# Two products of the attention swap places: values times output weight, and the denominators

**Profiler page.** How to read it: one execution, slowest core, us unless ns; L and a number is a source line. 1 busy time by engine, 2 the same in 40 slices (tenths; PEclk the granted TensorE clock), 3 DMA queues, 4 the chain that set the end, 5 groups by cost and what they waited for, 6 DMA issues and landing times.

```text
span 834.9 us, 10839 instructions
## 1 busy us (share of the span) xinstructions
PE 796.8 (95%) x3995; PEld 637.2 (76%) x3995; DVE 540.1 (65%) x741; ACT 250.0 (30%) x487; POOL 143.9 (17%) x95
## 2 busy tenths in 40 slices
PE   4999999999999999999999999997599999999997
PEld 3988757848477777577867878897498888888886
DVE  5877999989999999994978445078541111511112
ACT  4254223325411013024034432142532321432311
POOL 2011001120100000000400530031343430443400
PEclk9999999998999999999999999999599999999999
DMA  7533869796898787712043110000243120322001
GB/s 247 215 51 47 230 226 348 248 289 180 234 299 293 251 273 224 247 36 101 1 160 104 51 50 1 1 2 1 100 153 101 51 102 0 108 94 101 0 0 61
DMA packets 64211, 110.21 MB, mean 132 GB/s; under 512 B 6815, under 2 KB 16412, under 8 KB 64172
## 3 DMA queue, kind: packets, MB, share of 16 engines
q1 hardware_dynamic: 54476, 96.71, 34.4%
q0 software_dynamic: 6912, 7.70, 5.6%
q10 hardware_dynamic: 2784, 5.27, 1.7%
HBM read 105.81 MB, written 1.28 MB: 128 GB/s over the span
## 4 chain that ended last, share of the span: by engine, by line
PE 91%; DVE 4%; issue 2%; POOL 1%; ACT 1%; DVEq 1%; POOLq 0%
PE bank L1337 55%; PE bank L1779 13%; PE bank L1405 5%; PE bank L1551 4%; PE bank L1570 3%; PE bank L1563 2%; PE bank L1544 2%; PE bank L1658 2%; PE bank L1344 1%; PE bank L1453 1%; DVE slot L1014 1%; ACT slot L594 0%; DVE tmp L927 0%; PE bank L1536 0%; DVE slot L944 0%
## 5 line engine op out<-in xcount | busy, mean ns | idle before, releaser
L1031 DVE SCALAR_TENSOR_TENSOR weights<-weights,att 128x2048 f32<-128x2048 f32 x116 | 263.5, 2346 | 1.0 <-DVE weights L1031 0.5
L1318 DVE CAST hid_hi<-slot 128x626 fp32r<-128x626 f32 x32 | 17.4, 544 | 160.1 <-ACT slot L868 160.1
L1337 PE MATMUL bank<-half,ew_hi 128*128 128x314 f32 (+1 forms) x512 | 113.2, 310 | 2.2 <-POOL ew_lo L563 2.2
L1337 PE MATMUL bank<-AT,slot 125*128 125x312 f32 (+1 forms) x400 | 105.8, 426 | 0.0
L1337 PEld LDWEIGHTS bank<-AT,slot 125*128 125x128 f32 x400 | 75.6, 189 | 30.4 <-issue 1.3
L563 POOL TENSOR_TENSOR ew_lo<-weights,ew_hi 128x1024 fp32r<-128x1024 f32 x28 | 69.2, 2492 | 133.8 <-ACT ew_hi L850 133.8
L1337 PEld LDWEIGHTS bank<-half,ew_hi 128*128 128x128 f32 x512 | 87.8, 191 | 5.6 <-issue 2.9
L1337 PE MATMUL bank<-weights,slot 128*125 128x512 f32 (+5 forms) x306 | 86.0, 445 | 0.7 <-ACT slot L749 0.7
L868 ACT ACTIVATE slot<-bank,eb_now 128x312 f32<-128x312 f32 x64 | 33.3, 522 | 155.9 <-PE bank L1337 155.9
L1337 PE MATMUL bank<-half,ew_lo 128*128 128x312 f32 (+1 forms) x256 | 79.1, 309 | 0.0
L1337 PEld LDWEIGHTS bank<-weights,slot 128*125 128x125 f32 (+2 forms) x306 | 51.4, 201 | 30.3 <-issue 26.7
(11 more groups left out here) (290 smaller groups left out, 1127.2 us busy)
## 6 DMA issues: line engine op xcount, KB each, us to landing
weights<-in_L_gnn_basis SPq DMA_DIRECT2D x60, 1024.0 KB, 5.5
weights<-in_L_ffn_W SPq DMA_DIRECT2D x32, 512.0 KB, 4.4
weights<-in_L_mix_kqv_w SPq DMA_DIRECT2D x1, 3072.0 KB, 10.2
weights<-in_w_qkvT SPq DMA_DIRECT2D x3, 1024.0 KB, 5.3
slot<-slot POOLq DMA_DIRECT2D x10, 250.0 KB, 5.8
weights<-in_L_mix_mlp_w ACTq DMA_DIRECT2D x2, 1024.0 KB, 14.7
weights<-in_L_gnn_root ACTq DMA_DIRECT2D x2, 1024.0 KB, 8.7
slot<-in_row_mlp_b POOLq DMA_DIRECT2D x1, 1250.0 KB, 26.1
```

The source lines that it names most:

```text
L1031: ins = dve.scalar_tensor_tensor(wrel[layer][r], wmat(at), att[:, layer, r, b:b + 1], wrel[layer][r], ALU.mult, ALU.add)
L1318: dve.tensor_copy(hid_hi[:, f % 4, :], hid[:, f % 4, :]).then_inc(S("hid_high"), 1)
L1337: ins = pe.matmul(out, a, b, start=i == 0, stop=i == len(pairs) - 1)
```

**Starting point.**

| what | value |
|---|---|
| median of three runs | 837.09 us (834.49 to 837.97) |
| profiled execution, its time | 836.74 us |
| its span in the profile | 834.9 us |
| TensorE (PE) busy | 796.8 us, 95% |
| VectorE (DVE) busy | 540.1 us, 65% |
| ScalarE (ACT) busy | 250.0 us, 30% |
| TensorE in the chain that ended last | 91% |
| granted TensorE clock, 168 to 170 us and 172 to 174 us | 0.70 and 0.95 |

**Task.**

```python
# layer 0, attention branch: T = 625 tokens, 512 features, M = 256
kp, qp = prm_exp(k, w), prm_exp(q, w)                       # 625 x 256
D = jnp.einsum('btm,bm->bt', qp, jnp.sum(kp, axis=1))[..., None]   # denominators, 625
kptv = jnp.einsum('btn,btm->bnm', v, kp)                    # 512 x 256
y = jnp.einsum('btm,bnm->btn', qp, kptv) / (D + EPS_ATTN)
y = v + (y @ proj_w + proj_b)
h2 = layernorm(y, n2_g, n2_b)
h2 = gelu(h2 @ mlp_w1 + mlp_b1) @ mlp_w2 + mlp_b2
# layer 0, graph branch
w = jnp.einsum('rb,bio->rio', att, basis)                   # 2 x 512 x 512 from 30 bases
```

**Patch.** On TensorE, `pv` is issued straight after the transposes of the queries' features, and `D` behind it, ahead of `proj`. The waits move with their products, and the list that hands out PSUM banks and semaphore counts is reordered alike. The programs of the other engines stay as they are.

```diff
-              ("ks", 1), ("kptvA", 1), ("xdq", 1), ("kptvB", 1), ("qpT", 5), ("D", 1), ("pv", 2), ("proj", 5),
+              ("ks", 1), ("kptvA", 1), ("xdq", 1), ("kptvB", 1), ("qpT", 5), ("pv", 2), ("D", 1), ("proj", 5),
...
-            bk = claim(pe, "D")
-            pe.wait_ge(S("act_read"), READ0["ks"] + 1)
-            pe.wait_ge(S("act_read"), READ0["qpT"] + 5)
-            for j in range(TT):
-                ins = group(bk[0:P, j:j + 1], [(qpT[:, c, P * j:P * j + P], ksum[:, c:c + 1]) for c in range(2)])
-            ins.then_inc(S("psum_full"), 1)
             pe.wait_ge(S("act_read"), READ0["kptvB"] + 1)
             pe.wait_ge(S("projw_in"), 16)
             for c in range(2):
                 bk = claim(pe, "pv", c)
                 group(bk[:, :], [(vtkp[:, k, 128 * c:128 * c + 128], proj_w[:, k, :]) for k in range(KT)]).then_inc(S("psum_full"), 1)
+            bk = claim(pe, "D")
+            pe.wait_ge(S("act_read"), READ0["ks"] + 1)
+            pe.wait_ge(S("act_read"), READ0["qpT"] + 5)
+            for j in range(TT):
+                ins = group(bk[0:P, j:j + 1], [(qpT[:, c, P * j:P * j + P], ksum[:, c:c + 1]) for c in range(2)])
+            ins.then_inc(S("psum_full"), 1)
             pe.wait_ge(S("act_read"), READ0["pv"] + 2)
             rows_out("proj", qpT, pv, k_in=2)
```

More of the change, by code:

```diff
@@ L1467, in _ @@
                 ins.then_inc(S("psum_full"), 1)
+            pe.wait_ge(S("act_read"), READ0["kptvB"] + 1)
+            pe.wait_ge(S("projw_in"), 16)
+            for c in range(2):
+                bk = claim(pe, "pv", c)
+                group(bk[:, :], [(vtkp[:, k, 128 * c:128 * c + 128], proj_w[:, k, :]) for k in range(KT)]).then_inc(S("psum_full"), 1)
             bk = claim(pe, "D")
@@ L1474, in _ @@
             ins.then_inc(S("psum_full"), 1)
[L1475 to L1479, removed]
             pe.wait_ge(S("act_read"), READ0["pv"] + 2)
```

**After the run.** Run time went up by 0.88%.

The changed kernel took 844.04 us (842.95 to 845.14, four runs) against 836.36 us for the kernel before: a ratio of 1.0088, 95% interval [1.0062, 1.0114]. It is slower by about 7.7 us. A second measurement beside other runs of the kernel before gave 843.57 against 835.23 us, 1.0087 [1.0061, 1.0113]. The times are medians; a ratio is the one on record for all the runs and can differ a little from the quotient of the two medians.

A forecast was written before the change was run, and what follows sets the result against it. TensorE was taken to set the end, working almost without a gap behind this stretch. The gates' product starting 3.6 us later plus 1.4 us of half clock made about 5 us of loss: 842.0 us, range 838.8 to 845.0.

The forecast's parts named there:

- TensorE's own gain: Behind the queries' features' transposes: `pv` starts at about 164.5 instead of 167.71, takes about 7.1 us; `proj` starts about 3 us earlier.
- VectorE's delay: VectorE waits some 7 us for `D`; first row of `proj` at about 183.5 instead of 179.29, gates' product 3.6 us later.
- The clock: Gates' product and transposes behind it: more idle before them, so more runs at the half clock, an estimated 1.4 us.
- The way to no loss: VectorE's rows run faster than in the trace and the clock holds through the gates' product: about 839 us.
- the sums of bases had slack: VectorE's sums themselves have slack; no size was given.
- nothing later would change the loss: Behind the changed stretch the later path is TensorE's, so what delays it here delays everything.

**Why the prediction was right, and which term was too small.**

The forecast was 842.0 us (838.8 to 845.0), slower through VectorE. The measured 844.04 us lies in that range, and the mechanism is the one forecast. The main cause: VectorE runs its program in order and stops for the denominators ahead of four additions of bases (9.14 us) which do not need them; the change brought the denominators later, VectorE stood idle for 6.95 us, and the normalised rows that TensorE needs next came late. With the four additions put ahead of that wait, the changed kernel took 832.68 us against 835.45 for the kernel before, and with the wait alone made longer in the kernel before it took 846.33 against 835.23.

The figures below come from two traces of the kernel before and two of the changed kernel, taken as two pairs. Distances are counted from the transposes of the queries' features, the last work ahead of the changed lines. The gates' product is the short one of two columns that TensorE makes between the transposes of the normalised rows.

- TensorE's own gain was to be an early start of the product of values and output weight, that product in 7.1 us at the full clock, and the product of the queries' features behind it about 3 us earlier. The first took 7.03 to 7.04 us in all four traces with the new order and 8.81 in all four with the old one, and the second started 10.04 us after the transposes instead of 13.97 (175.48 less 165.44, 177.20 less 163.23), 3.9 us earlier. The gain is real, though its size is not sharp: 2.8 us by the medians, with an interval of 1.1 to 4.1, once VectorE makes its additions ahead of the wait. In the changed kernel it was lost because TensorE only came earlier to a wait.
- VectorE's delay was to shift the first row, where it begins on the output of the queries' features, by 4.2 us and the gates' product by 3.6. They shifted by 3.6 (19.70 us after the transposes instead of 16.06) and by 3.35 (26.85 instead of 23.51) in both pairs of traces.
- The clock was the term that was mis-sized. An extra 1.4 us was forecast for the gates' product and the transposes behind it, because more of that work would run at the half clock. In the two pairs of traces it was 2.3 and 4.4 us: from the start of that product to the next transposes it took 8.27 and 8.26 us after the change, and 5.94 and 4.29 before, and in the second pair the transposes took 0.45 more. Two things were missed. All of the gates' product ran at a granted clock of 0.50 after the change, and not just more of it than before; that alone makes the 2.3 us against the trace that the forecast went by. And that one trace of before, where the clock had fallen half way through, was taken as the level; a second trace of the same kernel shows the product at the full clock to its end. With unused products in TensorE's idle time the gates' product was back at 5.93 us, and the stretch from the transposes to the end of the neighbours' products (the graph branch's, behind the MLP) was 3.2 us shorter than in the changed kernel.
- The way to no loss that was named, faster rows on VectorE and a clock that holds, did not occur: the second normalised row was ready 6.15 us after the first row was begun instead of 6.28 (191.29 less 185.14), and the clock was at 0.50 when the gates' product began.
- That the sums of bases had slack and that nothing later would change the loss held: from the end of the neighbours' products to the end of the span, the four traces have 562.5 to 562.9 us.
- What remains open: the traces give a loss of 6.7 us on average (5.8 and 7.6 for the two pairs), the timed runs 7.7 and 8.3. The difference lies ahead of the changed lines, where the transposes began at 162.26 to 165.45 us over all eight traces of this case, in kernels of both orders. Whether the changed order makes the late start more frequent was not settled.

The Trainium skill, TensorE: Matmul & The Clock Gate, Part 1, says in its lines on queue depths that ScalarE and VectorE are strict FIFO (first in, first out), while TensorE can only draw weight loads ahead. The trace agrees: 6.95 us idle on VectorE with four additions behind the wait, which ran in that time without a break once they stood ahead of it.

**What to carry to other kernels.**

When a product is moved on one engine, look at the program of the engine that waits for it: not how long the wait grows, but what stands behind the wait and does not need it. Put that work ahead of the wait in the same change; here it turned 7.7 us of loss into 2.8 us of gain (by the medians). And where TensorE arrives early at a wait, look at the granted clock behind the wait too: here it fell to 0.50 in the idle time, and the short product that followed took 8.27 us instead of 5.94 or 4.29.

**What the runs showed of the hardware.**

- Products of two columns feel the clock nearly in full: the 40 instructions of the gates' product took 4.43 us at a granted clock of 1.00 (2.4 GHz) and 8.40 us at 0.50 (1.2 GHz). The clock also fell while they ran back to back: in the first trace of the kernel before TensorE was busy from 186 to 192 us, and the granted clock went from 1.00 over 0.81 to 0.50.
- The clock at a given instruction is not a property of the program. The same kernel had it at 0.50 from about 190 us in one trace and at 1.00 until 192 us in another, which made 1.65 us of difference in that one product. Likewise the product of the queries' features ran in 8.83 us in the changed kernel and in 10.52 us, with windows of 0.65 and 0.50, when only VectorE's program had been changed. The Trainium skill, TensorE: Matmul & The Clock Gate, Part 1, says of a kernel's start that the number of products at the low clock varies between runs of one kernel; the traces here show such a variation in the middle of one.
- Unused products shortened the run: with six more products of 512 columns in TensorE's idle time the kernel took 839.50 us against 843.57, of which 3.2 us show in the stretch that they can reach, and the granted clock was 1.00 when the gates' product began instead of 0.50. It fell to 0.50 in the course of that product all the same.
